# Attention over 32 images on one core: the roundings of batch 0 and the remainders of x for batch 2 issued at other places

## The chip, the cores and the metric

The kernel runs on one core of a Trainium2 chip. The metric is the device time of one execution in microseconds (us), as the median of several runs. All times with a position (such as 61.2) are microseconds from the start of the profiled span.

## What is computed

Each of 32 images has 256 channels and 32 x 32 = 1024 positions. The layer is self-attention over the positions, with a projection in front and behind and a residual:

```python
qkv = jnp.einsum('oc,bchw->bohw', w_in, x) + b_in[None, :, None, None]
q, k, v = jnp.split(qkv, 3, axis=1)
scores = jnp.einsum('bchw,bcHW->bhwHW', q, k).reshape(b, h, w, h * w) / math.sqrt(c)
attn = jax.nn.softmax(scores, axis=-1).reshape(b, h, w, h, w)
h = jnp.einsum('bhwHW,bcHW->bchw', attn, v)
out = jnp.einsum('oc,bchw->bohw', w_out, h) + b_out[None, :, None, None] + x
```

Everything is float32.

## The kernel before

**Products.** The projections are folded into each other ahead of the loop, so that a batch (an image) needs four kinds of products on TensorE (PE): `project` makes four tiles g of 128 x 512 from x, `scores` multiplies g with x, `values` multiplies the exponentials with x itself, laid out by token, and `outputs` applies the folded output weights. To keep precision, every operand is split into a rounded part `hi` and a remainder `lo`, and each product is three matmuls (lo by hi, hi by lo, hi by hi). ScalarE (ACT) makes the hi parts (`round_x`, `round_tokens`, `round_g`, `round_p`, `round_u`), GpSimd (POOL) and VectorE (DVE) the lo parts (`split_x`, `split_tokens`, `split_p` on GpSimd; `split_g`, `split_u` on VectorE).

**Batches and halves.** A batch b has two halves j of 512 queries; h = 2b + j numbers the halves through the whole kernel. A half has eight score tiles kt of 128 keys x 512 queries and four chunks c of two tiles. TensorE's order in batch b is: eight `scores` of half 0 (48 matmuls), `outputs` of the half h - 2 (12), `values` of h - 1 (48), eight `scores` of half 1 (48), `outputs` of h - 1 (12), `values` of h (48), and `project` for batch b + 1 (24): 240 matmuls. The score tiles and the g tiles go through a ring of four PSUM banks; a score tile of half 0 from kt = 4 on waits until ScalarE has taken the tile four before it out of its bank:

```python
pe.wait_ge(scores_out, scores_of(b, j, kt - (CB if kt < CB else RING)) + 1)
```

**The other engines.** ScalarE's `take_scores` moves a score tile to SBUF; before the first tile of a half it waits for the remainders and sums of the half that used the same buffer. VectorE takes the running maximum (`max_step_of`), spreads it (`maximum_everywhere`), subtracts it (`subtract_max`, chunk by chunk); ScalarE takes the exponential (`exp_chunk`) and rounds it (`round_p`); GpSimd makes its remainder (`split_p`) and the sums for the denominators (`sum_chunk` three times, `sum_pair`); VectorE turns these into reciprocals (`denominators`) and scales the outputs (`scale_output`); GpSimd adds the residual (`add_residual`).

**Tokens.** x laid out by token (`tok`, 1 MB a batch) has one buffer. It is loaded by SyncE (SP) once GpSimd has taken the remainders of the batch before it, and VectorE needs it in its `key_bias_step`, four of which stand ahead of `split_u` and of the second half's maxima:

```python
sp.wait_ge(xt_lo, HALVES * (b + 1))
load_tokens(b + 1)
```

**Order.** Every engine runs its instructions in the order in which they are written out; semaphores tie the engines together. Batch 0 is written out with `first=True`, the last batch with `last=True`, and the others run in a loop of two batches (`Fori`), an odd one and an even one. VectorE, TensorE and SyncE have loops of the same kind. In batch 0 ScalarE rounds the four g tiles of batch 1, then takes the four exponentials of half 1 with their four roundings between and behind them, then rounds u; only then come the score tiles of batch 1.

Of the kernel before, what the change touches and what calls it, by code (L numbers as in the profile page):

```python
# [31 lines left out]
def attention_program(nc, x, w_in, b_in, w_out, b_out, x_tok, w_out_t, out):  # L32
    B, C, H, W = x.shape
    P = 128
    N = H * W
    CB = C // P
    QH = 512
    HALVES = N // QH
# [5 lines left out]
    CHUNKS = KT // CHUNK  # L44
# [38 lines left out]
    with ExitStack() as ctx:  # L83
# [199 lines left out]
        @block.gpsimd  # L283
        def _(pool):
            def split_x(b, th):
                part = slice(th * QH, (th + 1) * QH)
                pool.wait_ge(x_hi, HALVES * b + th + 1)
                nc.gpsimd.tensor_tensor(xs["lo"][:, :, part], raw[:, :, part],  # L288
                                        xs["hi"][:, :, part].bitcast(F32), ALU.subtract).then_inc(x_lo, 1)

            def split_tokens(b, par, home=tok):
                pool.wait_ge(sk_step, KT * (b + 1))
                for th in range(HALVES):
                    part = slice(th * KT // HALVES, (th + 1) * KT // HALVES)
                    pool.wait_ge(xt_hi, HALVES * b + th + 1)
                    nc.gpsimd.tensor_tensor(xt[par]["lo"][:, part, :], home[:, part, :],
                                            xt[par]["hi"][:, part, :].bitcast(F32), ALU.subtract).then_inc(xt_lo, 1)

            def split_p(h, j, c):
                part = slice(CHUNK * c, CHUNK * (c + 1))  # L300
                pool.wait_ge(e_hi, CHUNKS * h + c + 1)
                nc.gpsimd.tensor_tensor(e["lo"][:, part, :], s[j][:, part, :], e["hi"][:, part, :].bitcast(F32),  # L302
                                        ALU.subtract).then_inc(e_lo, 1)

            def split_p_tile(h, j, kt):
                pool.wait_ge(e_hi, CHUNKS * h + 1)
                nc.gpsimd.tensor_tensor(e["lo"][:, kt, :], s[j][:, kt, :], e["hi"][:, kt, :].bitcast(F32),
                                        ALU.subtract).then_inc(e_lo, 1)

            def sum_chunk(h, j, c):  # L310
                pool.wait_ge(exp_done, CHUNKS * h + c + 1)
                wait(pool, sum_step, SUMS * h + c - 1)
                a = s[j][:, 0:CHUNK, :] if c == 1 else dsum2[:]
                nc.gpsimd.tensor_tensor(dsum2[:], a, s[j][:, CHUNK * c:CHUNK * (c + 1), :],  # L314
                                        ALU.add).then_inc(sum_step, 1)

            def sum_pair(h):
                pool.wait_ge(sum_step, SUMS * h + CHUNKS - 1)
                wait(pool, dsum_turned, h)
                nc.gpsimd.tensor_tensor(dsum[:], dsum2[:, 0, :], dsum2[:, 1, :], ALU.add).then_inc(sum_step, 1)  # L320

            def add_residual(b, j, par):
                h = HALVES * b + j
                pool.wait_ge(o_scaled, CB * (h + 1))
                pool.wait_ge(x_fb, CB * (b + 1))
                nc.gpsimd.tensor_tensor(o[j][:], o[j][:], res[par][:, :, j * QH:(j + 1) * QH],  # L326
                                        ALU.add).then_inc(o_ready, 1)

            nc.gpsimd.memset(ones[:], 1.0).then_inc(ones_ready, 1)
            nc.gpsimd.memset(ident[:], 0.0).then_inc(ident_zero, 1)  # L330
            pool.wait_ge(ident_zero, 1)
            nc.gpsimd.affine_select(out=ident[:], in_=ident[:], compare_op=ALU.not_equal, fill=1.0, base=0,
                                    pattern=[[-1, P]], channel_multiplier=1).then_inc(consts_ready, 1)
            pool.wait_ge(x_lo, 1)
            split_x(0, 1)
            pool.wait_ge(wout_loaded, 16)
            pool.wait_ge(bv_loaded, 16)
            nc.gpsimd.tensor_tensor(wb[:], wout[:], bv_row[:].unsqueeze(1).broadcast_to([P, CB, C]),
                                    ALU.mult).then_inc(wb_ready, 1)

            def batch(b, par, first=False, last=False):
                h = HALVES * b
                split_tokens(b, par, tok_first if first else tok)
                if not first:
                    add_residual(b - 1, 0, 1 - par)
                if first:
                    split_x(b + 1, 0)
                    pool.wait_ge(e_lo, 1)
                for c in range(1 if first else 0, CHUNKS):
                    split_p(h, 0, c)  # L350
                if first:
                    split_x(b + 1, 1)
                for c in range(1, CHUNKS):
                    sum_chunk(h, 0, c)
                sum_pair(h)
                if not first and not last:
                    for th in range(HALVES):
                        split_x(b + 1, th)
                if not first:
                    add_residual(b - 1, 1, 1 - par)  # L360

                if last:
                    for kt in range(CHUNK):
                        split_p_tile(h + 1, 1, kt)
                    for c in range(1, CHUNKS):
                        split_p(h + 1, 1, c)
                else:
                    for c in range(CHUNKS):
                        split_p(h + 1, 1, c)
                    for c in range(1, CHUNKS):  # L370
                        sum_chunk(h + 1, 1, c)
                    sum_pair(h + 1)

            batch(0, 0, first=True)
            with pool.Fori(0, B // 2 - 1) as i:
                batch(2 * i + 1, 1)
                batch(2 * i + 2, 0)
            batch(B - 1, 1, last=True)
            add_residual(B - 1, 0, 1)
            pool.wait_ge(o_scaled, CB * HALVES * B - 1)  # L380
            nc.gpsimd.tensor_tensor(o[1][:, 0, :], o[1][:, 0, :], res[1][:, 0, QH:], ALU.add).then_inc(first_added, 1)

        @block.scalar
        def _(act):
# [36 lines left out]
            def take_scores(b, j, kt, par):  # L421
                if kt == 0:

                    wait(act, e_lo, CHUNKS * (HALVES * b + j + 1 - HALVES))
                    wait(act, sum_step, SUMS * HALVES * b + SUMS * (j + 1 - HALVES))
                    act.wait_ge(sk_ready, b + 1)
                act.wait_ge(scores_full, scores_of(b, j, kt) + 1)
                nc.scalar.activation(s[j][:, kt, :], ring[score_slot(j, kt)][:], ACT.Identity,  # L428
                                     bias=sk[par][:, kt:kt + 1]).then_inc(scores_out, 1)
# [31 lines left out]
                    round_tokens(0, 0, t // 2, tok_first)  # L461
            key_bias(0, 0)

            def batch(b, par, first=False, last=False):
                h = HALVES * b
                for kt in range(KT):
                    take_scores(b, 0, kt, par)
                    if first and kt in (3, 5):
                        act.wait_ge(fb_ready, 1)
                        keep_residual(b, par, [kt // 2 - 1])  # L470
# [23 lines left out]
                if not last:  # L494
# [3 lines left out]
                        round_tokens(b + 1, 1 - par, th)  # L498
                    key_bias(b + 1, 1 - par)
                if first:  # L500
                    for t in range(GT):
                        round_g(b + 1, t)
                for c in range(CHUNKS):
                    exp_chunk(h + 1, 1, c)
                    if 0 < c < CHUNKS - 1 or (c > 0 and (first or last)):
                        round_p(h + 1, 1, c - 1)
                if first or last:
                    round_p(h + 1, 1, CHUNKS - 1)
                else:
                    for t in range(GT):  # L510
                        round_g(b + 1, t)
                        if t % 2 == 0:
                            round_p(h + 1, 1, CHUNKS - 2 + t // 2)
                for cb in range(CB):
                    round_u(h, cb)
                if last:
                    for cb in range(CB):
                        act.wait_ge(pv_tail, cb + 1)
# [1 line left out]
                        nc.scalar.copy(u["hi"][:, cb, :], ring[cb][:]).then_inc(u_hi, 1)  # L520

            batch(0, 0, first=True)
            with act.Fori(0, B // 2 - 1) as i:
                batch(2 * i + 1, 1)
                batch(2 * i + 2, 0)
            batch(B - 1, 1, last=True)
# [4 lines left out]
        def _(dve):  # L531
# [202 lines left out]
            def batch(b, par, first=False, last=False):  # L734
# [34 lines left out]
                if not first:  # L769
                    for ob in range(CB):  # L770
                        scale_output(b - 1, 1, ob)
                if first:
                    for t in range(GT):
                        split_g(b + 1, t)
                for c in range(CHUNKS):
                    subtract_max(h + 1, 1, c)
                if last:
                    dve.wait_ge(sum_step, SUMS * (h + 1))
                    tail_quads(h, dsum[:])
# [258 lines left out]
```

## Time and profile before

| what | value |
|---|---|
| median of 3 runs | 1769.36 us (1769.33 to 1769.37) |
| the profiled execution's own time | 1769.5 us |
| its span, first to last instruction | 1767.7 us |
| TensorE busy | 1754.7 us, 99% |
| GpSimd busy | 1593.7 us, 90% |
| VectorE busy | 1462.7 us, 83% |
| ScalarE busy | 1175.1 us, 66% |
| granted TensorE clock, mean over the span | 0.998 |
| DMA | 102.90 MB, mean 58 GB/s |

Busy is the time in which an engine had an instruction in it, over the span. The 1.8 us between the execution's own time and its span lie outside the first and last instruction.

### The profile page before, as it was taken

To read this page: it belongs to the slowest core of one execution; us is meant where nothing else is said; L and a number is where in the kernel's file an instruction comes from. 1 tells how busy PE (TensorE), PEld (TensorE's weight loads), DVE (VectorE), ACT (ScalarE), POOL (GpSimd) and SP (SyncE) were. 2 spreads that over 40 slices of the span, in tenths; PEclk is the share of its full clock that TensorE was granted. 3 is DMA by queue.
4 is the path that set the end of the run, shared out by engine and by line. 5 is a ranking of instruction groups with operands and counts; after the bars stand their busy time and mean duration, and the time that the engine had idled before them with its cause. 6 is when DMAs were issued, how large, how long until landed. Compare 5 with 4: busy or idle time off the path is not lost.

```text
span 1767.7 us, 27553 instructions
## 1 busy us (share of the span) xinstructions
PE 1754.7 (99%) x7732; PEld 1452.0 (82%) x7732; DVE 1462.7 (83%) x2985; ACT 1175.1 (66%) x1505; POOL 1593.7 (90%) x707
## 2 busy tenths in 40 slices
PE   9899999999999999999999999999999999999998
PEld 7688888888888888888888888888888888888887
DVE  7888987879878789787897878888788887889887
ACT  6676576776766766767666667666676675776763
POOL 3899898998989989899898998989999899998996
PEclk9999999999999999999999999999999999999999
DMA  4102122011221121210212201122112121021200
GB/s 128 42 31 72 60 71 72 18 66 60 72 72 36 48 71 60 72 58 26 71 60 72 71 18 66 63 69 71 41 43 71 60 71 60 24 71 60 71 24 36
DMA packets 69847, 102.90 MB, mean 58 GB/s; under 512 B 3328, under 2 KB 36480, under 8 KB 69760
## 3 DMA queue, kind: packets, MB, share of 16 engines
q1 hardware_dynamic: 68944, 101.85, 17.1%
q14 instruction: 79, 0.65, 0.1%
q10 hardware_dynamic: 816, 0.27, 0.1%
q8 instruction: 8, 0.13, 0.0%
HBM read 68.55 MB, written 33.55 MB: 58 GB/s over the span
## 4 chain that ended last, share of the span: by engine, by line
PE 98%; DMA 0%; ACT 0%; DVE 0%; issue 0%; POOL 0%; SPq 0%; ACTq 0%; DVEq 0%; POOLq 0%
PE ring L817 59%; PE pv L932 39%; PE ring L890 1%; DMA raw<-in_x 0%; PE pv L867 0%; POOL x_lo L288 0%; DVE s L619 0%; PE pv L941 0%; ACT s L435 0%; ACT e_hi L442 0%; ACT x_hi L390 0%; ACT u_hi L419 0%; DVE g_lo L632 0%; DVE ring L670 0%; ACT g_hi L413 0%
## 5 line engine op out<-in xcount | busy, mean ns | idle before, releaser
L302 POOL TENSOR_TENSOR e_lo<-s,e_hi 128x1024 fp32r<-128x1024 f32 x254 | 604.7, 2408 | 73.6 <-ACT e_hi L442 73.6
L428 ACT ACTIVATE s<-ring,sk 128x512 f32<-128x512 f32 x512 | 351.5, 693 | 210.0 <-PE ring L817 209.4
L435 ACT ACTIVATE s<-s 128x1024 f32<-128x1024 f32 x256 | 271.1, 1059 | 320.2 <-DVE s L619 315.9
L932 PE MATMUL pv<-e_hi,xt_lo 128*128 128x512 f32 x1008 | 392.3, 389 | 0.0
L932 PE MATMUL pv<-e_lo,xt_hi 128*128 128x512 f32 x1008 | 392.1, 389 | 0.0
L932 PE MATMUL pv<-e_hi,xt_hi 128*128 128x512 f32 x1008 | 392.1, 389 | 0.0
L817 PE MATMUL ring<-x_hi,g_lo 128*128 128x512 f32 x1024 | 316.6, 390 | 6.7 <-ACT s L428 6.7
L314 POOL TENSOR_TENSOR dsum<-dsum,s 128x1024 f32<-128x1024 f32 x126 | 302.7, 2402 | 18.1
L817 PE MATMUL ring<-x_lo,g_hi 128*128 128x512 f32 x1024 | 316.2, 390 | 0.0
L817 PE MATMUL ring<-x_hi,g_hi 128*128 128x512 f32 x1024 | 316.0, 390 | 0.0
L619 DVE TENSOR_TENSOR s<-s,mb 128x1024 f32<-128x1024 f32 x256 | 294.8, 1214 | 0.0
L542 DVE TENSOR_TENSOR mx<-mx,s 128x512 f32<-128x512 f32 x384 | 268.3, 699 | 26.2 <-ACT s L428 14.2
L442 ACT CAST e_hi<-s 128x1024 fp32r<-128x1024 f32 x256 | 265.7, 1039 | 0.1
L632 DVE SCALAR_TENSOR_TENSOR g_lo<-ring,gq,g_hi 128x512 fp32r<-128x512 f32 x128 | 96.1, 751 | 176.4 <-ACT g_hi L413 176.1
L817 PEld LDWEIGHTS ring<-x_hi,g_lo 128*128 128x128 f32 x1024 | 192.7, 188 | 47.3 <-ACT s L428 7.4
L817 PEld LDWEIGHTS ring<-x_hi,g_hi 128*128 128x128 f32 x1024 | 192.8, 188 | 40.2
L817 PEld LDWEIGHTS ring<-x_lo,g_hi 128*128 128x128 f32 x1024 | 192.8, 188 | 40.2
L932 PEld LDWEIGHTS pv<-e_hi,xt_lo 128*128 128x128 f32 x1008 | 189.2, 188 | 39.9 <-POOL e_lo L302 0.4
L932 PEld LDWEIGHTS pv<-e_hi,xt_hi 128*128 128x128 f32 x1008 | 189.2, 188 | 39.3
L932 PEld LDWEIGHTS pv<-e_lo,xt_hi 128*128 128x128 f32 x1008 | 189.2, 188 | 39.2
L326 POOL TENSOR_TENSOR o<-o,res 128x1024 f32<-128x1024 f32 x63 | 152.0, 2413 | 40.9 <-DVE o L662 40.9
L288 POOL TENSOR_TENSOR x_lo<-raw,x_hi 128x1024 fp32r<-128x1024 f32 x63 | 151.4, 2423 | 19.4 <-ACT x_hi L390 19.3
(110 smaller groups left out, 2433.7 us busy)
## 6 DMA issues: line engine op xcount, KB each, us to landing
raw<-in_x SPq DMA_DIRECT2D x64, 512.0 KB, 4.5
out<-o SPq DMA_DIRECT2D x63, 512.0 KB, 2.8
tok<-in_x_tok SPq DMA_DIRECT2D x31, 1024.0 KB, 5.3
s<-in_x_tok SPq DMA_DIRECT2D x1, 1024.0 KB, 9.2
tok<-in_L_conv_w_in SPq DMA_DIRECT2D x1, 512.0 KB, 3.7
tok<-in_L_conv_w_out SPq DMA_DIRECT2D x1, 256.0 KB, 9.4
tok<-in_L_conv_w_in SPq DMA_DIRECT2D x1, 256.0 KB, 7.7
wout_t<-in_w_out_t SPq DMA_DIRECT2D x1, 256.0 KB, 7.8
```

Source lines behind the costliest of these rows:

```text
L288: nc.gpsimd.tensor_tensor(xs["lo"][:, :, part], raw[:, :, part], xs["hi"][:, :, part].bitcast(F32), ALU.subtract).then_inc(x_lo, 1)
L302: nc.gpsimd.tensor_tensor(e["lo"][:, part, :], s[j][:, part, :], e["hi"][:, part, :].bitcast(F32), ALU.subtract).then_inc(e_lo, 1)
L314: nc.gpsimd.tensor_tensor(dsum2[:], a, s[j][:, CHUNK * c:CHUNK * (c + 1), :], ALU.add).then_inc(sum_step, 1)
L326: nc.gpsimd.tensor_tensor(o[j][:], o[j][:], res[par][:, :, j * QH:(j + 1) * QH], ALU.add).then_inc(o_ready, 1)
L428: nc.scalar.activation(s[j][:, kt, :], ring[score_slot(j, kt)][:], ACT.Identity, bias=sk[par][:, kt:kt + 1]).then_inc(scores_out, 1)
L435: nc.scalar.activation(s[j][:, part, :], s[j][:, part, :], ACT.Exp, scale=SCALE).then_inc(exp_done, 1)
L442: nc.scalar.copy(e["hi"][:, part, :], s[j][:, part, :]).then_inc(e_hi, 1)
L542: nc.vector.tensor_tensor(mx[:], mx[:], s[j][:, kt, :], ALU.max).then_inc(max_step, 1)
L619: nc.vector.tensor_tensor(part, part, mb[:].unsqueeze(1).broadcast_to([P, CHUNK, QH]), ALU.subtract).then_inc(sub_done, 1)
L632: nc.vector.scalar_tensor_tensor(out=g["lo"][:, i, part], in0=ring[G_SLOT[t]][:], scalar=gq[:, i:i + 1], in1=g["hi"][:, i, part].bitcast(F ...
L817: last = nc.tensor.matmul(dst, stationary(a, cb), moving(m_, cb), start=(i == 0), stop=(i == len(steps) - 1))
L932: last = nc.tensor.matmul(pv[ob][:], xt[par][a][:, kt, ob * P:(ob + 1) * P], e[m_][:, kt, :], start=(kt == 0 and i == 0), stop=(kt == KT - ...
```

## The change

Four things. (1) On ScalarE, batches 1 and 2 are written out ahead of the loop, which starts at batch 3 and runs one time less; the same on GpSimd. (2) On ScalarE in batch 0, `round_u` moves ahead of the four `round_g`, the first three exponentials of half 1 stand after the second, third and fourth `round_g`, and the fourth exponential and all four `round_p` of that half move into batch 1, between its score tiles. (3) On VectorE in batch 0, `split_g` stands between the subtractions instead of ahead of them. (4) On GpSimd in batch 1 (`second=True`), `split_x` for batch 2 stands ahead of the three `sum_chunk` and `sum_pair` of half 0 instead of behind them.

```diff
# GpSimd
-            def batch(b, par, first=False, last=False):
+            def batch(b, par, first=False, second=False, last=False):
...
                 if first:
                     split_x(b + 1, 1)
+                if second:
+                    for th in range(HALVES):
+                        split_x(b + 1, th)
                 for c in range(1, CHUNKS):
                     sum_chunk(h, 0, c)
                 sum_pair(h)
-                if not first and not last:
+                if not first and not second and not last:
                     for th in range(HALVES):
                         split_x(b + 1, th)
...
             batch(0, 0, first=True)
-            with pool.Fori(0, B // 2 - 1) as i:
+            batch(1, 1, second=True)
+            batch(2, 0)
+            with pool.Fori(1, B // 2 - 1) as i:
# ScalarE
                 for kt in range(KT):
                     take_scores(b, 0, kt, par)
+                    if second and kt in (1, 3, 4, 5):
+                        round_p(h - 1, 1, (1, 3, 4, 5).index(kt))
+                    if second and kt == 2:
+                        exp_chunk(h - 1, 1, CHUNKS - 1)
...
                 if first:
+                    for cb in range(CB):
+                        round_u(h, cb)
                     for t in range(GT):
                         round_g(b + 1, t)
-                for c in range(CHUNKS):
-                    exp_chunk(h + 1, 1, c)
-                    if 0 < c < CHUNKS - 1 or (c > 0 and (first or last)):
-                        round_p(h + 1, 1, c - 1)
-                if first or last:
-                    round_p(h + 1, 1, CHUNKS - 1)
+                        if t > 0:
+                            exp_chunk(h + 1, 1, t - 1)
                 else:
-                    for t in range(GT):
-                        round_g(b + 1, t)
-                        if t % 2 == 0:
-                            round_p(h + 1, 1, CHUNKS - 2 + t // 2)
-                for cb in range(CB):
-                    round_u(h, cb)
+                    for c in range(CHUNKS):
+                        exp_chunk(h + 1, 1, c)
+                        if 0 < c < CHUNKS - 1 or (c > 0 and last):
+                            round_p(h + 1, 1, c - 1)
+                    if last:
+                        round_p(h + 1, 1, CHUNKS - 1)
+                    else:
+                        for t in range(GT):
+                            round_g(b + 1, t)
+                            if t % 2 == 0:
+                                round_p(h + 1, 1, CHUNKS - 2 + t // 2)
+                    for cb in range(CB):
+                        round_u(h, cb)
...
             batch(0, 0, first=True)
-            with act.Fori(0, B // 2 - 1) as i:
+            batch(1, 1, second=True)
+            batch(2, 0)
+            with act.Fori(1, B // 2 - 1) as i:
# VectorE
-                if first:
-                    for t in range(GT):
-                        split_g(b + 1, t)
                 for c in range(CHUNKS):
                     subtract_max(h + 1, 1, c)
+                    if first:
+                        for t in ((0, 1), (2,), (3,), ())[c]:
+                            split_g(b + 1, t)
```

## Rows read from the trace of the kernel before

**Rows 1.** The page's chain that ended last: share of the span by engine.

```profile
PE 98%; DMA 0%; ACT 0%; DVE 0%; issue 0%; POOL 0%; SPq 0%; ACTq 0%; DVEq 0%; POOLq 0%
```

**Rows 2.** Waits of TensorE, whole span: total us, times, longest us.

```profile
PE ring L817 <- ACT s L428: 6.7, 1, 6.7
...
PE ring L817 <- POOL x_lo L288: 0.7, 1, 0.7
```

**Rows 3.** Timeline of TensorE: start, us, line, operation, count, [idle before it].

```profile
60.70 0.61 PE L817 MATMUL ring<-x_hi,g_hi 128*128 128x512 f32 x2
68.01 1.22 PE L817 MATMUL ring<-x_hi,g_lo 128*128 128x512 f32 x2 [6.70 <-ACT s L428]
...
119.52 0.62 PE L817 MATMUL ring<-x_hi,g_lo 128*128 128x512 f32 x2
...
228.32 0.61 PE L817 MATMUL ring<-x_hi,g_lo 128*128 128x512 f32 x2
```

**Rows 4.** Stretches: length, busy us of each engine, granted clock, DMA share, GB/s.

```profile
61.20:68.00 6.80, 0.12 (x1) 0.00 (x0) 1.79 (x3) 6.80 (x10) 6.24 (x3) 0.88 0.00 1
68.00:73.20 5.20, 5.19 (x12) 4.14 (x13) 4.87 (x13) 2.39 (x4) 5.20 (x3) 0.50 0.00 0
```

**Rows 5.** Timeline of ScalarE, batches 0, 1 and 3.

```profile
58.55 2.19 ACT L435 ACTIVATE s<-s 128x1024 f32<-128x1024 f32 x2 [1.95 <-DVE s L619]
...
66.31 1.06 ACT L419 CAST u_hi<-pv 128x512 fp32r<-128x512 f32 x2
67.27 2.43 ACT L428 ACTIVATE s<-ring,sk 128x512 f32<-128x512 f32 x4
...
113.68 1.06 ACT L435 ACTIVATE s<-s 128x1024 f32<-128x1024 f32 x1
...
223.88 1.05 ACT L435 ACTIVATE s<-s 128x1024 f32<-128x1024 f32 x1
```

**Rows 6.** Timeline of VectorE, batches 0, 1 and 3.

```profile
51.50 0.73 DVE L567 STREAM_TRANSPOSE mb<-m 128x512 f32<-128x512 f32 x1
...
57.31 4.61 DVE L619 TENSOR_TENSOR s<-s,mb 128x1024 f32<-128x1024 f32 x4
66.92 1.29 DVE L654 TENSOR_TENSOR u_lo<-pv,u_hi 128x512 fp32r<-128x512 f32 x2 [5.01 <-ACT u_hi L419]
...
82.88 4.61 DVE L619 TENSOR_TENSOR s<-s,mb 128x1024 f32<-128x1024 f32 x4
...
91.97 0.42 DVE L648 SCALAR_TENSOR_TENSOR products<-tok,mb 128x256 f32<-128x256 f32 x1
...
93.71 1.28 DVE L654 TENSOR_TENSOR u_lo<-pv,u_hi 128x512 fp32r<-128x512 f32 x2
...
101.49 0.70 DVE L542 TENSOR_TENSOR mx<-mx,s 128x512 f32<-128x512 f32 x1 [0.33 <-ACT s L428]
...
107.50 4.61 DVE L619 TENSOR_TENSOR s<-s,mb 128x1024 f32<-128x1024 f32 x4
...
227.05 1.59 DVE L632 SCALAR_TENSOR_TENSOR g_lo<-ring,gq,g_hi 128x512 fp32r<-128x512 f32 x2 [0.76 <-ACT g_hi L413]
```

**Rows 7.** Timeline of GpSimd, batches 0 and 1.

```profile
56.73 1.29 POOL L320 TENSOR_TENSOR dsum<-dsum 128x512 f32<-128x512 f32 x1
61.76 9.33 POOL L302 TENSOR_TENSOR e_lo<-s,e_hi 128x1024 fp32r<-128x1024 f32 x4 [3.74 <-ACT e_hi L442]
...
79.85 4.79 POOL L296 TENSOR_TENSOR xt_lo<-tok,xt_hi 128x1024 fp32r<-128x1024 f32 x2
...
106.78 4.81 POOL L288 TENSOR_TENSOR x_lo<-raw,x_hi 128x1024 fp32r<-128x1024 f32 x2
```

**Rows 8.** Loads of tok: issue to landing, five loads from 20 to 260.

```profile
DMA to landing us min/median/max: 5.1/5.4/7.8
```

**Rows 9.** The same, for the one load issued between 84 and 87.

```profile
DMA to landing us min/median/max: 5.1/5.1/5.1
```

**Rows 10.** Waits of VectorE, whole span: total us, times, longest us.

```profile
DVE dsum_t L573 <- issue: 29.6, 14, 2.4
```

More of the change, by code:

```diff
@@ L462, in _, with batch @@
             key_bias(0, 0)
-            def batch(b, par, first=False, last=False):
+            def batch(b, par, first=False, second=False, last=False):
                 h = HALVES * b
```

## The prediction

> **What bounds the kernel now.** I read the chain that ended last first: TensorE holds 98% of it [rows 1], so only time in which TensorE stands, or runs slowly, can be won. Then its waits: over the whole span one counts, 6.7 us for ScalarE's `take_scores` [rows 2]. The timeline places it: TensorE has issued score tile 3 of batch 1 and goes on at 68.01 [rows 3]. Two batches, 480 matmuls, take 228.32 - 119.52 = 108.8 us [rows 3], 0.2267 us for one; so tile 4 was due at 60.70 + 2 x 0.2267 = 61.15, and 6.86 us are lost. The stretches show a second loss: the clock is 0.50 from 68.0 to 73.2 [rows 4], and 5.2 us at half speed cost 2.6. Both together, counted otherwise: from 61.15 to the first score matmul of batch 2 there are 24 + 12 + 48 + 48 + 12 + 48 + 24 = 216 matmuls, 48.96 us, so it was due at 110.1; it comes at 119.52 [rows 3]. The prize is 9.4 us; the rest of the kernel is matmuls without a gap.
>
> Why ScalarE is late: at 58.55 it begins the four exponentials and four roundings of batch 0's second half, ends them at 66.31, rounds u, and takes the first tile at 67.27 [rows 5]. That is 7.76 / 8 = 0.97 us for an exponential or rounding, and 2.43 / 4 = 0.61 for a tile taken.
>
> **The new order around the wait.** VectorE has the maximum spread at 51.50 + 0.73 = 52.23 and subtracts in 4.61 / 4 = 1.15 a chunk [rows 6]; a `split_g` takes 1.59 / 2 = 0.8 [rows 6]. Three subtractions and three splits put chunk 2 at about 58.0, in step with ScalarE's roundings of g. So ScalarE starts exponential 2 at 58.0 and tile 0 at 58.9; GpSimd's sums, for which tile 0 also waits, end at 56.73 + 1.29 = 58.02 [rows 7]. Tile 0 is out at 59.6, and behind it tile 1, a rounding, tile 2, an exponential and tile 3: 0.6 + 0.97 + 0.6 + 0.97 + 0.6, out at 63.3. TensorE needs them at 61.15 and 61.15 + 3 x 1.36 = 65.23. Both are in time by 1.6 us or more, and tile 5 (66.5) is ahead of the `outputs` that want its bank (67.95). The 6.7 us wait goes, and the slow clock with it: -9.4. If exponential 2 came more than 1.6 us later than this, each further microsecond would cost one.
>
> **What is late next: the tokens.** The four roundings moved between tiles end at about 61.1, 64.2, 65.8 and 67.3. GpSimd starts its remainders at 61.1 instead of 61.76, idles 0.7 for the second, and at 2.33 each ends them at 71.2; before it was 61.76 + 9.33 = 71.1 [rows 7]. Its sums and the remainders of batch 1's tokens stay where they were, the latter ending at 79.85 + 4.79 = 84.64 [rows 7]. Only then may SyncE load `tok` for batch 2, and that very load took 5.1 us [rows 9]: it lands at 89.8 in both kernels. Before, VectorE reached `key_bias_step` at 91.97 [rows 6], after the landing. Now its `split_u` of batch 0 runs at about 59.8 instead of 66.92 [rows 6], and all up to the key biases is 7.1 earlier (the subtractions of 82.88 [rows 6] come at 75.8): it is there at 84.9 and stands 5 us. Queued behind are four key biases (93.71 - 91.97 = 1.74 us), two `split_u` (1.28) [rows 6], then the maxima of the second half. TensorE's `outputs` of batch 0's second half need these `split_u`: done at 89.8 + 1.74 + 1.28 = 92.8, while TensorE would be there at 61.15 + 132 x 0.2267 = 91.1. **First new wait: 1.8 us.**
>
> VectorE then needs, from key bias to first subtraction, 107.50 - 91.97 = 15.5 us, less two waits of 0.33 for scores (one is shown) that now lie ready [rows 6]: first subtraction at 104.7. ScalarE's fourth exponential follows 113.68 - 107.50 = 6.2 later [rows 5, 6], at 110.9. From there to the second g remainder, in a batch in which ScalarE does not wait for TensorE, is 223.88 to 227.05 + 0.8 = 4.0 us [rows 5, 6]: 114.85. The scores of batch 2 need it. TensorE, 1.8 late, would be there at 111.9. **Second new wait: 2.9 us.** Together: 9.4 - 1.8 - 2.9 = 4.7, or directly 119.52 - 114.85 = 4.7.
>
> Bounds of this: the five loads land after 5.1 to 7.8 us, median 5.4 [rows 8]. I take 5.1, since it is this load, with the same store beside it; at 7.8 all of it is 2.7 later and the gain is 2.0. GpSimd's place I hold to within 0.3.
>
> **x ahead of sums** (GpSimd, batch 1). GpSimd works without a gap from 84.6: residual and four remainders, 2.4 + 9.4, to 96.5; x for batch 2 to 98.9 and 101.3 (4.81 for both [rows 7]); `project` starts at 106.5. In the old order the sums (79.85 - 71.1 = 8.8) come first and x ends at 107.7 and 110.1: the first `project` would wait 1.2. But its tile is rounded by ScalarE only after 110.9 + 0.97, so this wait is swallowed by the second one. Worth 0 here, 1.2 if the second wait were gone. The sums end at 110.1; their first user, the take of batch 2's first tile, comes at 116.2. VectorE's `denominators` come later still.
>
> **Writing out batches.** It removes one pass of the loops of ScalarE and GpSimd; their instructions are the same. VectorE stands 2.1 us in the mean (29.6 / 14) at the turn of its loop [rows 10]; the page shows no such wait for these two. Zero, with a loss bounded by the rival below.
>
> **After batch 2.** GpSimd has 1593.7 / 32 = 49.8 us of work a batch against 54.4 of TensorE and follows. VectorE's slack is small: in batch 3, which starts with its loop's turn, the second g remainder is there at 227.8 and TensorE needs it at 228.3 [rows 3, 6]. VectorE is then 4.4 to 4.7 earlier than before, like TensorE, and in batch 2 it again waits for scores, which puts the two in step. I take 0; bounds 0 and -0.5.
>
> **The clock in the new waits.** From 61.2 to 68.0 the mean is 0.88 [rows 4]: 0.12 x 2 x 6.8 = 1.6 us at half, so it fell at 66.4, after TensorE had stood 5.2 us. The wait of 0.7 [rows 2] left no mark: the span's mean of 0.998 leaves 7 us at the lower level, and 66.4 to 73.2 is 6.8 of them. Waits of 1.8 and 2.9 lie between; 2.9 is slightly nearer to 0.7. I take no fall. A fall after the first would only shorten the second wait; after the second it costs up to 2.6.
>
> The Trainium skill's page "TensorE: Matmul & The Clock Gate", section "A second HAM failure mode: psum-queue depth-cycling", tells of a kernel in which short idle spells between groups of matmuls were enough to let the clock fall again and again. By that rule both new waits lower the clock, and the sum is the second rival's; by the rows above it is not.
>
> **Sum.** Span 1767.7 - 4.7 = 1763.0; the execution's own time 1769.5 - 4.7 = 1764.8, and the runs' median of 1769.36, 0.14 lower, gives 1764.7.
>
> **Rivals.**
> 1. Less comes back as a wait. If ScalarE's chain is not late, only the first wait stays: 1769.4 - 7.6 = 1761.8. If the tokens bind nothing, all is won: 1760.0. For it: 7 us of VectorE's lead. Against it: `tok` has one buffer, and GpSimd frees it at 84.6 either way. Chances 0.06 and 0.04.
> 2. The clock falls in the second wait: 1764.7 + 2.6 = 1767.3. For: 2.9 is over half of 5.2. Chance 0.13.
> 3. The tokens land as late as the slowest of five: gain 2.0, 1767.4. Here the change hardly does what it says, one wait being replaced by another. Chance 0.10.
> 4. Slower. ScalarE's longer program puts its loop at another place, and it stands at the loop's turn as VectorE does [rows 10]. At 2.1 us, less the slack of 0.5, over the 13 turns left, that is 21 us: 1786. It decides from (4.7 + 3.5) / 13 + 0.5 = 1.1 us a turn. Against: the bodies are unchanged and ScalarE turns today without a wait. Chance 0.07.
>
> **Numbers.** The forecast, 1764.7, has chance 0.60 and an own range of 1764.0 to 1765.7 (GpSimd 0.3, VectorE's 0.5, a landing up to 0.7 later). 0.2% is 3.5 us, about what can be told from no change. Faster: 0.60 + 0.06 + 0.04 = 0.70; within 0.2%, rivals 2 and 3: 0.23; slower 0.07. The range reaches from 1761.8 to the later tokens with the GpSimd bound, 1767.7, and leaves out the full gain and the slower case.
>
> **What would show it.** Right: no TensorE wait before score tile 4 of batch 1, first tile taken near 59; VectorE idle some 5 us before batch 2's first key bias; TensorE waits of about 1.8 at the `outputs` after batch 1's scores and 2.9 at the first scores of batch 2; clock 1.00 throughout; from then on everything 4.7 earlier. Wrong: a wait still standing at tile 4, tokens landing elsewhere than 89.8, a lower clock after 112, or new waits in the odd batches.

## Result and profile after

The changed kernel takes 1765.34 us as the median of 11 runs (1764.82 to 1767.69) against 1769.37 (1769.03 to 1770.44) of the kernel before, run beside it: a ratio of 0.9978, 95% interval 0.9970 to 0.9987. That is 4.0 us, 0.23%, faster. The profiled execution took 1764.94 us with a span of 1763.1, 4.6 less than before. Three of the 11 runs lie apart from the rest, at 1767.1 to 1767.7; they are taken up below.

The chain that ended last is still TensorE, but 6% of it now lie on what TensorE waits for, GpSimd first:

```profile
PE 94%; POOL 2%; ACT 1%; issue 1%; DVE 1%; DMA 1%; SPq 0%; DVEq 0%; POOLq 0%; ACTq 0%
```

TensorE's waits in the changed kernel (total us, times, longest). The 6.7 us of [rows 2] are gone, two others stand in their place:

```profile
PE ring L833 <- DVE u_lo L670: 2.2, 1, 2.2
...
PE ring L833 <- DVE g_lo L648: 0.6, 1, 0.6
```

TensorE's timeline in the changed kernel, to be set against [rows 3]. The first row is `outputs` of batch 0's second half, the second the first scores of batch 2, at 114.79 instead of 119.52:

```profile
93.29 1.19 PE L833 MATMUL ring<-u_hi,wv_lo 128*128 128x512 f32 x2 [2.19 <-DVE u_lo L670]
...
114.79 0.74 PE L833 MATMUL ring<-x_hi,g_lo 128*128 128x512 f32 x2 [0.63 <-DVE g_lo L648]
```

ScalarE's timeline, against [rows 5]: exponential 2, then two tiles taken, starting at 58.52 instead of 67.27:

```profile
57.55 1.06 ACT L440 ACTIVATE s<-s 128x1024 f32<-128x1024 f32 x1
58.52 1.25 ACT L433 ACTIVATE s<-ring,sk 128x512 f32<-128x512 f32 x2
```

VectorE's timeline, against [rows 6]. It runs 7.7 us earlier up to the key biases, stands 5.8 us for the tokens, and is then only 1.9 us earlier than before; the subtractions come 2.9 us earlier:

```profile
59.23 1.28 DVE L670 TENSOR_TENSOR u_lo<-pv,u_hi 128x512 fp32r<-128x512 f32 x2
...
75.18 4.61 DVE L635 TENSOR_TENSOR s<-s,mb 128x1024 f32<-128x1024 f32 x4
...
90.12 0.42 DVE L664 SCALAR_TENSOR_TENSOR products<-tok,mb 128x256 f32<-128x256 f32 x1 [5.82 <-DMA tok<-in_x_tok]
...
91.86 1.28 DVE L670 TENSOR_TENSOR u_lo<-pv,u_hi 128x512 fp32r<-128x512 f32 x2
...
104.63 4.61 DVE L635 TENSOR_TENSOR s<-s,mb 128x1024 f32<-128x1024 f32 x4
...
113.99 1.41 DVE L648 SCALAR_TENSOR_TENSOR g_lo<-ring,gq,g_hi 128x512 fp32r<-128x512 f32 x2 [0.77 <-ACT g_hi L418]
```

GpSimd's timeline, against [rows 7]: the token remainders of batch 1 end at 84.58 (84.64 before), x of batch 2 begins at 96.24 instead of 106.78:

```profile
60.78 2.40 POOL L302 TENSOR_TENSOR e_lo<-s,e_hi 128x1024 fp32r<-128x1024 f32 x1 [2.93 <-ACT e_hi L447]
...
79.78 4.80 POOL L296 TENSOR_TENSOR xt_lo<-tok,xt_hi 128x1024 fp32r<-128x1024 f32 x2
...
96.24 4.80 POOL L288 TENSOR_TENSOR x_lo<-raw,x_hi 128x1024 fp32r<-128x1024 f32 x2
```

The token load of batch 2, issue to landing, against [rows 9]:

```profile
DMA to landing us min/median/max: 5.2/5.2/5.2
```

Stretches of the changed kernel (columns as in [rows 4]). After the first wait the clock is at its lower level, 1.2 GHz: a mean of 0.87 leaves 0.13 x 2 x 13.6 = 3.5 us of it (3.4 in slices of 1 us). From 106.5 on it is full:

```profile
91.10:92.90 1.80, 0.00 (x0) 0.00 (x0) 1.77 (x6) 1.77 (x3) 1.80 (x2) 1.00 0.00 0
92.90:106.50 13.60, 13.21 (x51) 10.85 (x52) 13.17 (x30) 3.62 (x5) 13.31 (x7) 0.87 0.01 1
106.50:112.00 5.50, 5.50 (x26) 4.54 (x25) 2.73 (x3) 5.43 (x7) 5.42 (x3) 1.00 0.01 1
```

So the old wait and its slow clock (9.4 us) gave way to a wait of 2.2, a slow clock that costs 3.4 / 2 = 1.7, and a wait of 0.6. From batch 2 on TensorE has no further wait.

### The profile page after: what moved, and what is told of

The parts are those of the page before. It is cut to its first block, busy times and chain, and to the rows that moved or that the text cites. A ratio compares the mean times of both kernels' runs of the same rounds, so it can differ in the third digit from the quotient of the medians.

```text
span 1763.1 us, 27459 instructions
## 1 busy us (share of the span) xinstructions
PE 1754.0 (99%) x7732; PEld 1451.5 (82%) x7732; DVE 1462.0 (83%) x2985; ACT 1174.0 (67%) x1505; POOL 1593.2 (90%) x707
## 4 chain that ended last, share of the span: by engine, by line
PE 94%; POOL 2%; ACT 1%; issue 1%; DVE 1%; DMA 1%; SPq 0%; DVEq 0%; POOLq 0%; ACTq 0%
PE ring L833 57%; PE pv L948 37%; POOL dsum L314 1%; PE ring L906 1%; DMA raw<-in_x 0%; ACT s L440 0%; ACT e_hi L447 0%; POOL e_lo L302 0%; DMA tok<-in_x_tok 0%; POOL xt_lo L296 0%; POOL x_lo L288 0%; ACT s L433 0%; ACT x_hi L395 0%; PE pv L883 0%; DVE s L635 0%
```

## Experiments

The theory: the prize of 9.4 us is there, and half of it is taken back by the token load of batch 2, which GpSimd's place in its queue holds at 84.6, and by the work of VectorE and ScalarE that is queued behind it. The main rivals: x ahead of the sums carries part of the gain; the waits come from the engines' work as such; only the first wait counts.

**x behind the sums again.** In the changed kernel, GpSimd's batch 1 as before:

```diff
-                if second:
-                    for th in range(HALVES):
-                        split_x(b + 1, th)
...
-                if not first and not second and not last:
+                if not first and not last:
```

> The changed kernel with x of batch 2 behind the sums again on GpSimd; everything else changed. My theory: the gain is bounded by the token load of batch 2 and the chain behind it on VectorE and ScalarE, so x ahead of the sums is worth nothing: the first project of batch 2 waits for its x by about 1 us, and the wait of 0.6 us at the next scores shrinks by as much. Same time as the changed kernel, 1764.9 +- 0.4. Rival (x ahead of sums carries part of the gain): 1.2 to 3 us slower, 1766 to 1768.

1765.28 us (1764.75 to 1765.60, 11 runs), ratio to before 0.9976 (0.9967 to 0.9985): the same median as with x ahead. None of these 11 runs is above 1765.60, where the changed kernel has some above 1767; whether that is the edit or chance is not shown. TensorE's waits are 2.1 and 0.6 again, and there is none at `project`, where I had expected one of 1 us. GpSimd's timeline shows x 9.4 us later; its first half is ready near 108, and TensorE, held up by the first wait and the slow clock, starts `project` at 109.0:

```profile
105.59 4.79 POOL L288 TENSOR_TENSOR x_lo<-raw,x_hi 128x1024 fp32r<-128x1024 f32 x2
```

**x ahead alone.** The kernel before with only this, and with ScalarE's and GpSimd's batches 1 and 2 written out:

```diff
+                if second:
+                    for th in range(HALVES):
+                        split_x(b + 1, th)
...
-            with pool.Fori(0, B // 2 - 1) as i:
+            batch(1, 1, second=True)
+            batch(2, 0)
+            with pool.Fori(1, B // 2 - 1) as i:
...
-            with act.Fori(0, B // 2 - 1) as i:
+            batch(1, 1)
+            batch(2, 0)
+            with act.Fori(1, B // 2 - 1) as i:
```

> The kernel before with only GpSimd's part (x of batch 2 ahead of sums) and with batches 1 and 2 of ScalarE and GpSimd written out; order of ScalarE and VectorE as before. My theory: nothing here touches the 6.7 us wait, so 1769.4 +- 0.4, the same as before. Rival (writing out or x ahead gains by itself): 1766 to 1768; rival (writing out costs at the loops' turns): over 1770.

1769.25 us (1768.95 to 1770.21), ratio 1.0000 (0.9991 to 1.0009). TensorE's old wait is whole (its timeline, first fence), and GpSimd, whose queue is in order, even stands 4.4 us ahead of x without harm (its timeline, second fence). Neither part gains or costs; rival 4's stand at the loops' turns does not show.

```profile
68.01 1.22 PE L824 MATMUL ring<-x_hi,g_lo 128*128 128x512 f32 x2 [6.70 <-ACT s L433]
```

```profile
102.01 4.79 POOL L288 TENSOR_TENSOR x_lo<-raw,x_hi 128x1024 fp32r<-128x1024 f32 x2 [4.40 <-ACT x_hi L395]
```

The clock falls in this old wait too, 0.21 x 2 x 1 = 0.4 us before 66.0, at 65.6; in the kernel before it fell at 66.4:

```profile
65.00:66.00 1.00, 0.00 (x0) 0.00 (x0) 0.00 (x0) 1.00 (x2) 1.00 (x1) 0.79 0.00 0
```

**Tokens early.** The changed kernel, with the token remainders of batch 1 in GpSimd's idle time at the end of batch 0's first half:

```diff
-                split_tokens(b, par, tok_first if first else tok)
+                if not second:
+                    split_tokens(b, par, tok_first if first else tok)
...
                 if not first:
                     add_residual(b - 1, 1, 1 - par)
+                if first:
+                    split_tokens(b + 1, 1 - par)
```

> The changed kernel with GpSimd's token remainders of batch 1 moved from the start of batch 1 to batch 0, ahead of the remainders of its second half, where GpSimd stands 2.9 us anyway. The load of batch 2's tokens can then be issued at about 71 instead of 84.6. My theory (the token load sets both new waits): VectorE's 5.8 us wait ahead of the key biases goes, both new TensorE waits go, the whole 9.4 us is won: 1760.1, with 1759.7 to 1761.0. Rival (the waits come from ScalarE's and VectorE's work as such): 1764 to 1765, no change. Rival (GpSimd falls behind, since the remainders of the second half come 1 us later): a wait at values or project, over 1765.

1760.77 us (1760.49 to 1761.29, 5 runs), ratio to before 0.9952 (0.9938 to 0.9965), 4.6 us faster than the changed kernel and the best of all. GpSimd's timeline shows the remainders at 58 and the second half's behind them:

```profile
58.24 4.79 POOL L296 TENSOR_TENSOR xt_lo<-tok,xt_hi 128x1024 fp32r<-128x1024 f32 x2
62.98 9.53 POOL L302 TENSOR_TENSOR e_lo<-s,e_hi 128x1024 fp32r<-128x1024 f32 x4
```

The load is issued at 71.7 instead of 84.6 and, beside the load of x, takes 8.4 us; it lands at 80.1, and VectorE no longer waits for it:

```profile
tok<-in_x_tok SPq DMA_DIRECT2D x1, 1024.0 KB, 8.4
```

All of TensorE's waits, over the whole span, are these two of the start:

```profile
PE pv L970 <- POOL ones L329: 1.0, 1, 1.0
PE ring L836 <- POOL x_lo L288: 0.4, 1, 0.4
```

Both new waits went with one load. The edit also takes 4.8 us of work out of GpSimd's batch 1; the late key biases below, which leave GpSimd's order alone, win nearly as much, so it is VectorE's wait for the load, and not GpSimd's lighter queue, that counts.

**g first.** The changed kernel with VectorE's g remainders ahead of the subtractions and the exponentials behind all g roundings. (The two must go together: each engine's queue waits on the other's.)

```diff
-                        if t > 0:
-                            exp_chunk(h + 1, 1, t - 1)
+                    for c in range(CHUNKS - 1):
+                        exp_chunk(h + 1, 1, c)
...
+                if first:
+                    for t in range(GT):
+                        split_g(b + 1, t)
                 for c in range(CHUNKS):
                     subtract_max(h + 1, 1, c)
-                    if first:
-                        for t in ((0, 1), (2,), (3,), ())[c]:
-                            split_g(b + 1, t)
```

> The changed kernel with VectorE's four g remainders ahead of the subtractions again and ScalarE's three exponentials behind its four g roundings; the roundings of p stay between the scores of batch 1. My theory: the first tile is taken 3 us later, TensorE waits only about 1.3 us at score tile 4, but GpSimd gets its first rounded chunk 3.2 us later, so the token load and all behind it is 3.2 us later: 1764.9 + 3.2 = 1768 (1767.3 to 1768.8). Rival (only the wait at score tile 4 counts): it is swallowed by the later waits, 1765, or adds 1.3, 1766.2.

1768.44 us (1767.80 to 1768.88), ratio 0.9994 (0.9985 to 1.0003): 3.1 us are lost, though the wait at score tile 4 is only 1.2. VectorE's key biases start 3.2 us later than in the changed kernel, since GpSimd's whole queue, and the token load with it, starts that much later. Two fences, VectorE's timeline and TensorE's:

```profile
93.36 0.42 DVE L664 SCALAR_TENSOR_TENSOR products<-tok,mb 128x256 f32<-128x256 f32 x1 [5.93 <-DMA tok<-in_x_tok]
```

```profile
62.40 0.73 PE L833 MATMUL ring<-x_hi,g_lo 128*128 128x512 f32 x2 [1.18 <-ACT s L433]
96.53 0.70 PE L833 MATMUL ring<-u_hi,wv_lo 128*128 128x512 f32 x2 [3.90 <-DVE u_lo L670]
118.05 0.73 PE L833 MATMUL ring<-x_hi,g_lo 128*128 128x512 f32 x2 [0.61 <-DVE g_lo L648]
```

**split_u first.** The changed kernel with VectorE's batches 1 and 2 written out, and in batch 1 `split_u` ahead of the key biases:

```diff
+                    if second:
+                        for cb in range(CB):
+                            split_u(h - 1, cb)
                     if not last:
                         for kt in range(KT // 2):
                             key_bias_step(b + 1, kt)
-                    for cb in range(CB):
+                    for cb in range(0 if second else CB):
                         split_u(h - 1, cb)
```

> The changed kernel with VectorE's batch 1 written out and its two split_u of batch 0's second half ahead of the first four key biases, so that they fall into VectorE's wait for the tokens. My theory (the token load and the chain behind it set the scores of batch 2, wherever TensorE stands before): the first TensorE wait of 2.2 us goes, the chain behind the tokens is 1.2 us shorter, TensorE stands once, about 3.6 us, ahead of the scores of batch 2: 1763.7 if the clock holds, 1766.3 if it falls to half after that wait, as it did after 6.7 us. Rival (what is lost is the first wait with its slow clock): 1761.

1765.87 us (1765.28 to 1766.60), ratio 0.9979 (0.9970 to 0.9988), no better than the changed kernel. The first wait is gone and the second is 3.9 (3.6 expected), as the theory has it; the rival's 1761 is ruled out. The clock fell, so the expectation's second case held, though it cost less than the 2.6 put down: the stretches show (0.03 x 2 + 1.00 + 0.32 x 2) x 2 = 3.4 us at half, at most 1.7 lost. TensorE's timeline and the stretches:

```profile
114.10 1.22 PE L838 MATMUL ring<-x_hi,g_lo 128*128 128x512 f32 x2 [3.92 <-DVE g_lo L648]
```

```profile
112.00:114.00 2.00, 0.00 (x0) 0.00 (x0) 1.23 (x3) 2.00 (x4) 2.00 (x2) 0.97 0.31 117
114.00:116.00 2.00, 1.90 (x5) 1.52 (x6) 1.31 (x3) 2.00 (x4) 2.00 (x2) 0.50 0.39 145
116.00:118.00 2.00, 2.00 (x8) 1.58 (x7) 1.97 (x5) 1.01 (x2) 2.00 (x2) 0.68 0.00 0
```

**Key biases late.** The changed kernel with VectorE's batches 1 and 2 written out, and all eight key biases behind the late maxima:

```diff
-                    if not last:
+                    if not last and not late:
                         for kt in range(KT // 2):
                             key_bias_step(b + 1, kt)
...
+                    elif late and kt >= KT // 2:
+                        key_bias_step(b + 1, 2 * kt - KT)
+                        key_bias_step(b + 1, 2 * kt - KT + 1)
```

> The changed kernel with VectorE's batches 1 and 2 written out and there all eight key biases of the next batch behind the maxima of score tiles 4 to 7 of the second half, two behind each, instead of four ahead of split_u and one behind each. The tokens land as late as in the changed kernel. My theory: nothing on TensorE's path waits for them any more; split_u is done near 86; the maxima end 3.6 us earlier; a wait of about 1 us is left ahead of the scores of batch 2: 1761.2 (1760.5 to 1762). Rival (the load itself, not the order behind it, sets the time): 1764.9, no change.

1761.45 us (1760.94 to 1761.60, 5 runs), ratio 0.9953 (0.9940 to 0.9967). The load lands no earlier; only what was queued behind it has moved. One TensorE wait of 0.7 is left, ahead of batch 2's scores:

```profile
111.00 0.73 PE L838 MATMUL ring<-x_hi,g_lo 128*128 128x512 f32 x2 [0.66 <-DVE g_lo L648]
```

**Key biases late, x behind the sums.** The edit of the first experiment on top of this one.

> The kernel with the late key biases, and x of batch 2 behind the sums again on GpSimd. My theory: x ahead of the sums was worth nothing only because a later wait covered it; with the token waits gone, the first project of batch 2 waits for x, about 2.9 us (x at 107.4, project due at 104.5), of which about 1 covers what was left at the scores: 1.8 us slower than with x ahead, 1763.0 (1762.3 to 1764). Rival (x ahead never matters): the same as with x ahead.

1765.46 us (1764.72 to 1765.87, 10 runs), ratio 0.9976 (0.9967 to 0.9986): 4.0 slower than with x ahead, where 1.8 was expected. The wait at `project` came at its size, 3.0. What was missing in the expectation is the clock: it is 0.58 and 0.56 over the next 4 us, which is 3.4 us at half and 1.7 lost. So x ahead of the sums does count once the token waits are gone and GpSimd still has the tokens in its queue. TensorE's timeline and the stretches:

```profile
108.01 0.94 PE L835 MATMUL ring<-x_hi,at_lo 128*128 128x512 f32 x2 [2.98 <-POOL x_lo L288]
```

```profile
108.00:110.00 2.00, 1.99 (x5) 1.60 (x6) 0.00 (x0) 0.18 (x1) 2.00 (x1) 0.58 0.00 0
110.00:112.00 2.00, 2.00 (x7) 1.54 (x6) 0.58 (x1) 1.31 (x2) 2.00 (x2) 0.56 0.00 0
```

**Tokens early, x behind the sums.** The same edit on the kernel with early tokens.

> The kernel with the early tokens, and x of batch 2 behind the sums again on GpSimd. GpSimd ended its four remainders at 93.2 there, and x would now end 8.8 us later: at about 104.4 and 106.8, while the two parts of project are due at about 105.0 and 107.7. My theory: in time by half a microsecond or more, the same as with the early tokens alone, 1760.8 +- 0.5; so x ahead of the sums is worth nothing beside the early tokens, though it counts beside the late key biases. Rival (x ahead counts wherever the token waits are gone): 2 to 4 us slower, 1763 to 1765.

1761.19 us (1760.60 to 1761.36, 5 runs), ratio 0.9953 (0.9939 to 0.9966), not to be told from the 1760.77 with x ahead. TensorE has no wait after the start. GpSimd begins x at 102.55, so that the halves are ready near 105.0 and 107.4, with little to spare before `project`:

```profile
102.55 4.80 POOL L288 TENSOR_TENSOR x_lo<-raw,x_hi 128x1024 fp32r<-128x1024 f32 x2
```

**The changed kernel again**, without an edit, for the runs that lie apart.

> The changed kernel once more, for the spread of its runs: three of eleven were 2.3 us above the others. My theory: in these the clock falls in the second wait and not in the first; a profile of such a run shows the first wait at its full 1.8 to 2.2, the second at 2.5 or more, and half the clock behind it for some 5 us; a profile of the others shows the slow clock behind the first wait, or none. Rival: a token load that lands 2 to 3 us later in these runs.

1765.42 us (1764.48 to 1767.35, 11 runs), ratio 0.9977 (0.9968 to 0.9986), with two runs above 1767. Its profile is of a run of 1765.48: waits of 2.4 and 0.6, and behind the first a clock at half (a mean of 0.60 from 94 to 98).

> The changed kernel, a look at one more profile, for the runs 2.3 us above the others. If this one is such a run (1767.0 to 1767.8), my theory wants a clock at half behind the second wait; the rival wants a later token load.

> As the look before it: a run of 1767.0 to 1767.8 should show half the clock behind the second wait (theory), or a later token load (rival); a run near 1765 the slow clock behind the first wait, or none.

> As the two looks before it: a run of 1767.0 to 1767.8 should show half the clock behind the second wait (theory), or a later token load (rival).

These three executions took 1767.23, 1765.27 and 1764.68 us; the first is one of the runs in question. In it the token load took 5.1 us, as in the other two, and it was issued at 85.5 instead of 84.5 to 85.1, so a load that lands 2 to 3 us later is ruled out. Its timeline of TensorE and its stretches:

```profile
94.01 0.70 PE L833 MATMUL ring<-u_hi,wv_lo 128*128 128x512 f32 x2 [2.07 <-DVE u_lo L670]
115.52 0.73 PE L833 MATMUL ring<-x_hi,g_lo 128*128 128x512 f32 x2 [2.19 <-DVE g_lo L648]
```

```profile
94.00:98.00 4.00, 3.99 (x18) 3.29 (x19) 3.90 (x7) 2.44 (x3) 4.00 (x3) 1.00 0.00 0
...
116.00:118.00 2.00, 2.00 (x7) 1.57 (x6) 1.31 (x3) 1.74 (x4) 2.00 (x2) 0.54 0.00 0
118.00:120.00 2.00, 2.00 (x7) 1.52 (x7) 1.97 (x4) 0.69 (x1) 2.00 (x1) 0.61 0.00 0
```

The clock held after the first wait and fell after the second. In the other two (1765.27 and 1764.68, in this order) it fell after the first, and the second wait was 0.6, as in the profile of the result:

```profile
94.00:98.00 4.00, 4.00 (x13) 3.14 (x12) 3.90 (x8) 2.04 (x3) 4.00 (x3) 0.61 0.00 0
94.00:98.00 4.00, 4.00 (x14) 3.13 (x13) 3.90 (x10) 1.48 (x2) 4.00 (x2) 0.66 0.00 0
```

A fall after the first wait is paid out of the second; a fall after the second is paid in full. The second wait is 2.2 here, not the 2.5 or more of the expectation. The fall is not all of the difference: the span of the run of 1767.23 exceeds those of the other four profiles of the changed kernel by 1.7 to 2.5 us, of which about 1.6 come behind the first scores of batch 2. The rest, 0.1 to 0.9, was there before them: they begin at 115.52 here and at 114.57 to 115.38 in the other four.

## Why the prediction was right, and where it missed

- **The wait at score tile 4.** Right: no such wait is left, the first tile is taken at 58.5 (58.9 foretold), and every tile is in time. Its slow clock went with it.
- **The tokens.** Right, and shown by three experiments: taking the load out of the way (tokens early) wins both waits back, moving only the work behind it (key biases late) nearly so, and delaying GpSimd's start by 3.2 us (g first) costs 3.1. The remainders end at 84.58 (84.64 foretold) and the load, issued at 84.6, takes 5.2 and lands at 89.8, as foretold; the key biases start 0.3 after that, at 90.1, a step that the prediction put at nothing.
- **Two new waits, 1.8 and 2.9, together 4.7.** The end of the chain was right: 114.79 for the first scores of batch 2, 114.85 foretold. That it is so close is in part luck, for two misses cancel: the key biases start 0.3 later than foretold, and VectorE needs 104.63 - 90.12 = 14.5 us from there to the first subtraction instead of 14.9. The sizes of the waits were less good: 2.07 + 2.19 = 4.3 in the run whose clock held after the first wait. The late start of the key biases lengthens the first wait and leaves less for the second.
- **No fall of the clock in the new waits.** Wrong. The step took 2.9 us as nearer to the 0.7 us wait that left no mark than to the 5.2 us after which the clock fell. But 5.2 was the place of one fall in one wait, and not a measure: with the same wait of 6.7 us the clock fell 0.8 earlier in the run with x ahead alone. In the changed kernel it fell once in each of the five profiles, after a wait of 2.1 to 2.4 us. Four times it was the first wait. The prediction had said that such a fall would only shorten the second wait, and so it was: 1.7 us of slow work took the place of most of the second wait, and the forecast held although the clock did not. Once it was the second, in the run of 1767.23. That this is the second rival's 1767.3 is in part luck: the fall cost 1.7 and not the rival's 2.6, and this run was up to 0.9 late before it. Six of 25 runs of the changed kernel lie in that group by their times, so it was not a case apart; one of the six has a profile, and for the other five the cause is taken from their times alone. The Trainium skill's page "TensorE: Matmul & The Clock Gate", section "A second HAM failure mode: psum-queue depth-cycling", tells of a kernel in which frequent short idle spells between groups of matmuls let the clock swing. The runs agree in so far as waits of 2.1 us were followed by a fall; but only one of the two waits was, in each profile.
- **x ahead of the sums and the written-out batches.** Right: worth nothing here, alone or beside the rest. The bound, 1.2 if the second wait were gone, left the first wait in place. With both token waits gone TensorE comes to `project` at 105.0 instead of 106.5, and x ahead is worth 4.0 beside late key biases: a wait of 3.0 and 1.7 of slow clock, less the 0.7 that it takes off the scores' wait.
- **After batch 2.** Right: no TensorE wait follows in any profile, and the odd batches' small slack held.

## What to carry to other kernels

A wait that is removed can come back at the next buffer that is freed late, as here. Follow what the faster engine will ask for next, back to the transfer and to the place in another engine's in-order queue from which that transfer is released; here one 1 MB buffer, freed by work that could stand 20 us earlier, in part in an idle stretch, decided half of the gain. And price a wait of TensorE of the sizes seen here, 2.1 us and more, with a slow clock that may come behind it: a second wait can hide that price (the changed kernel), and where no wait follows it is paid in full (`split_u` first, and x behind the sums beside the late key biases).

## What the runs showed of the hardware

TensorE's clock fell to half around waits of 2.1 to 3.9 us in each of nine profiles that had one (five of the changed kernel, x behind sums, g first, split_u first, key biases late with x behind the sums), once in each, and stayed there for 3.4 us, some 1.7 us lost. In the kernel before, with a wait of 6.7, it was at half for 6.8 us. It did not fall for the 0.7 us wait of the late key biases, nor for the 1.2 us wait of g first, nor for the first of the two waits in the run of 1767.23, which at 2.07 was no shorter than those after which it fell elsewhere; which of two like waits is hit is not settled.
